# Seven batches on TensorE and one on ScalarE in the first layer's sum, Wv in four loads, the next layer's statistics moved

**Profile.** How to read it: one execution, slowest core, us unless ns; L and a number is a source line. 1 busy time by engine, 2 the same in 40 slices (tenths; PEclk the granted TensorE clock), 3 DMA queues, 4 the chain that set the end, 5 groups by cost and what they waited for, 6 DMA issues and landing times.

```text
span 1986.4 us, 23643 instructions; the slowest of 8 cores (1970.3 to 1986.4 us)
## 1 busy us (share of the span) xinstructions
PE 1687.0 (85%) x8330; PEld 801.6 (40%) x8330; DVE 885.1 (45%) x1699; ACT 691.1 (35%) x1051; POOL 196.4 (10%) x272
## 2 busy tenths in 40 slices
PE   1999999681399996898999999999999995289997
PEld 0444444230244442444554444444444442144443
DVE  3788888387421115436442432442222346611222
ACT  4788887047412223410323221340001110722112
POOL 2212121020301004000000000000000000300002
PEclk8999999895599997999999999999999998589999
DMA  9776773385227729920010010571044322173445
GB/s 277 217 233 203 221 217 123 66 147 105 86 43 128 127 53 205 246 48 1 1 44 22 22 43 1 104 135 27 1 70 85 58 43 53 43 233 64 85 85 85
DMA packets 69425, 201.14 MB, mean 101 GB/s; under 512 B 4606, under 2 KB 4670, under 8 KB 69312
## 3 DMA queue, kind: packets, MB, share of 16 engines
q0 software_dynamic: 40960, 94.76, 26.7%
q1 hardware_dynamic: 28352, 104.88, 16.5%
HBM read 228.97 MB, written 33.59 MB: 132 GB/s over the span
## 4 chain that ended last, share of the span: by engine, by line
PE 78%; DMA 7%; DVE 7%; issue 4%; ACT 2%; DVEq 1%; POOL 0%; ACTq 0%; another core or an unknown queue 0%; SPq 0%; POOLq 0%
PE v_h1ps L971 11%; PE v_h2ps L983 10%; PE yps L478 10%; PE mlp_a L1653 6%; PE mlp_a L1641 5%; PE ab_bank L1488 5%; PE ab_bank L1526 3%; PE mlp_a L1667 3%; PE ab_bank L1439 3%; PE mlp_r L1667 3%; PE ab_big L1413 3%; PE qps L499 3%; PE ab_bank L1432 3%; PE ab_bank L1382 3%; PE ab_bank L1501 2%
## 5 line engine op out<-in xcount | busy, mean ns | idle before, releaser
L478 PE MATMUL yps<-ring,diag 128*128 128x512 f32 x512 | 225.9, 599 | 12.1 <-POOL diag L374 12.1
L971 PE MATMUL v_h1ps<-m_sel_fm,m_w 128*128 128x512 bf16 x1024 | 222.5, 379 | 0.0
L983 PE MATMUL v_h2ps<-m_w,m_h1q 128*128 128x512 bf16 x1024 | 222.3, 379 | 0.0
L918 ACT ACTIVATE m_h1q<-v_h1ps,fb_s 128x512 bf16<-128x512 f32 x128 | 87.8, 687 | 294.4 <-PE v_h1ps L971 294.4
L891 DVE TENSOR_TENSOR m_acc<-v_h2ps,m_acc 128x512 f32<-128x512 f32 x96 | 66.3, 691 | 262.0 <-PE v_h2ps L983 262.0
L547 DVE SCALAR_TENSOR_TENSOR scr_v<-ring,wvs_bc 128x1024 bf16<-128x1024 f32 x128 | 152.6, 1211 | 0.6 <-issue 0.6
L971 PEld LDWEIGHTS v_h1ps<-m_sel_fm,m_w 128*128 128x128 bf16 x1024 | 100.3, 98 | 120.4 <-issue 0.3
L983 PEld LDWEIGHTS v_h2ps<-m_w,m_h1q 128*128 128x128 bf16 x1024 | 100.1, 98 | 120.9
L478 PEld LDWEIGHTS yps<-ring,diag 128*128 128x128 f32 x512 | 96.9, 192 | 128.8 <-issue 128.8
L1625 ACT ACTIVATE gate_prod<-mlp_a 128x512 bf16<-128x512 f32 x64 | 38.2, 597 | 273.8 <-PE mlp_a L1641 273.6
L1641 PE MATMUL mlp_a<-xln_fm,wg_buf 128*128 128x512 bf16 x512 | 113.8, 383 | 2.6 <-ACT gate_prod L1625 2.6
(11 more groups left out here) (263 smaller groups left out, 2251.4 us busy)
## 6 DMA issues: line engine op xcount, KB each, us to landing
ring<-x_all SPq DMA_DIRECT2D x64, 1024.0 KB, 6.8
m_w<-fW POOLq DMA_DIRECT2D x16, 2048.0 KB, 14.4
x_tok<-x_all POOLq DMA_DIRECT2D x16, 512.0 KB, 7.8
y_dram<-x_tok SPq DMA_DIRECT2D x4, 2048.0 KB, 26.6
x_tok<-y_dram SPq DMA_DIRECT2D x16, 512.0 KB, 4.4
x_tok<-y_dram POOLq DMA_DIRECT2D x16, 512.0 KB, 6.0
out<-x_tok SPq DMA_DIRECT2D x4, 2048.0 KB, 21.1
m_sel_tok<-sel_dram SPq DMA_DIRECT2D x8, 514.0 KB, 6.0
```

The lines of the kernel that those rows point to most:

```text
L478: ii = t.matmul(yps[tt % 2][:, h * 512:(h + 1) * 512], lhsT=diag_of(n), rhs=x_tile(n)[:, h * 512:(h + 1) * 512], start=(n % B == 0), stop= ...
L918: s.activation(out=h1q[:, ft * D + h * 512:ft * D + (h + 1) * 512], in_=h1ps[n % 4][:, :], func=AF.Gelu_apprx_tanh, bias=fb1_s[:, q * 8 + ...
L971: ii = t.matmul(h1ps[n % 4][:, :], lhsT=w1[:, dt * D + ft * P:dt * D + (ft + 1) * P], rhs=sel_fm[:, dt * D + h * 512:dt * D + (h + 1) * 51 ...
L983: ii = t.matmul(h2ps[m % 4][:, :], lhsT=h1q[:, ff * D + rt * P:ff * D + (rt + 1) * P], rhs=w2[:, ff * D + h * 512:ff * D + (h + 1) * 512], ...
```

**Starting point.**

| | us |
|---|---|
| median of 3 runs (lowest, highest) | 1994.77 (1994.53, 1999.36) |
| the profiled execution, its own time | 1988.95 |
| its slowest core's span | 1986.4 |
| PE busy in the span | 1687.0 (85%) |
| 160 to 200 us: PE, DVE, ACT busy, of 40 us | 37.98, 33.01, 33.75 |
| eight transposes of y; DVE's copy of them | 0.61; 0.69 |
| the wait for Wk at the end of the first stage, from 361.29 us on | 18.25 |
| PE idle between the first FFN's sums and the next layer's transposes | 14.73 |

**Task.**

```python
Q = jnp.einsum('bti,id->btd', x, Wq)
K = jnp.einsum('bti,id->btd', x, Wk)
V = jnp.einsum('bti,id->btd', x, Wv)
m = jnp.einsum('btd,bt->td', K, V.sum(axis=-1))     # a sum over the 8 batches
def step(s, mt):
    s_new = gamma * s + mt
    return (s_new, s_new)
_, states = jax.lax.scan(step, jnp.zeros((D,), x.dtype), m[1:])
S = jnp.concatenate([states[:1], states], axis=0).reshape(-1, T).T
return S[None, :, :] * Q
...
# the FFN: the better-scored half of the tokens
processed = jnp.einsum('bkf,fd->bkd', gelu(jnp.einsum('bkd,df->bkf', selected, W1) + b1), W2) + b2
output = x.at[top_idx].add(weights * processed)     # then layernorm, and the next attention
```

**Modification.** Batch 7 of each tile row leaves PE: ACT scales it by its coefficient into an unused part of `x_tok` (`z_scale`), and DVE adds it when it takes y out of PSUM. PE's order changes: the second half row of the sum comes between the own row's transposes and its projection. DVE's `y_evict` moves behind the second coefficients. Wv is loaded in four pieces, split between DVE and ACT, and the first loads of x wait for the third piece. At the end of the first FFN DVE takes one pair of statistics among the sums, and the second pair and the scales behind them.

```diff
+NPE = 7
         def attn_a_sync(s):
-            for h in range(2):
+            for h in range(4):
...
+            s.wait_ge(sem('a_wv2'), at('a_wv2', 16))
             for u in range(NUNIT):
...
+                    if old % 4 == 3:
+                        s.wait_ge(sem('a_z'), at('a_z', old // 4 + 1))
...
+            def z_scale(tt):
+                n = B * tt + NPE
+                s.wait_ge(sem('a_coef'), at('a_coef', 2 * tt + 2))
+                if tt >= 2:
+                    s.wait_ge(sem('a_ysum'), at('a_ysum', tt - 1))
+                s.activation(out=z_of(tt), in_=x_tile(n), func=AF.Identity, scale=coef[:, n:n + 1]).then_inc(sem('a_z'), 1)
...
             for tt in range(NT):
                 stats(2 * tt)
+                if tt >= 1:
+                    z_scale(tt - 1)
+                if tt >= 2:
+                    q_evict(tt - 2)
                 stats(2 * tt + 1)
-                if tt >= 1:
-                    q_evict(tt - 1)
                 own_norm(tt)
...
         def attn_a_tensor(t):
...
                     n = 4 * gi + j
-                    t.wait_ge(sem('a_diag'), at('a_diag', n + 1))
+                    if n % B >= NPE:
+                        continue
+                    t.wait_ge(sem('a_diag'), at('a_diag', diag_no(n)))
...
             for tt in range(1, NT):
                 y_rows(2 * tt - 1)
+                own_transpose(tt - 1)
+                y_rows(2 * tt)
                 own_project(tt - 1)
                 y_transpose(tt - 1)
-                y_rows(2 * tt)
...
             def y_finish(tt):
...
-                    ii = v.tensor_scalar(out=y16[...], in0=yps[tt % 2][...], scalar1=nbias[:, tt:tt + 1], scalar2=None, op0=ALU.add)
+                    ii = v.scalar_tensor_tensor(out=y16[...], in0=yps[tt % 2][...], scalar=nbias[:, tt:tt + 1], in1=z_of(tt)[...], op0=ALU.add, op1=ALU.add)
...
                 tiles(2 * tt + 1)
+                coefs(2 * tt + 1)
+                mean_term(tt)
                 if tt >= 1:
                     y_evict(tt - 1)
-                coefs(2 * tt + 1)
-                mean_term(tt)
...
         def mod_vector(v):
-                if inv == 0 and m in (60, 62):
-                    norm_stats(v, (m - 60) // 2)
-            if inv == 0:
-                norm_group_roots(v, 0)
-                norm_scales(v, 0)
+                if inv == 0 and m == 61:
+                    norm_stats(v, 0)
...
         def attn_b_vector(v):
             v.tensor_copy(btw16, btw)
+            norm_stats(v, 1)
+            norm_group_roots(v, 0)
+            norm_scales(v, 0)
             h_evict(0)
```

More of the change, by code:

```diff
@@ L62 @@
     [('a_wvsum_s', 1), ('ab_xrl3', 64)],
+    [('a_wv2', 16)],
+    [('a_wv3', 16)],
     [('ab_m_hem', 16)],
@@ L80 @@
     [('a_coef', 32), ('ab_pev', 64)],
-    [('a_diag', 128), ('ab_invT', 4)],
+    [('a_diag', 112), ('ab_invT', 4)],
     [('a_ymm', 64), ('ab_invTe', 4)],
+    [('a_z', 16)],
     [('a_ysum', 16), ('ab_invA', 24)],
@@ L336, in unit_of, with z_of, diag_no, ymm_no @@
             return n // 2
+        def z_of(tt):
+            return x_tok[:, (NT - 2 + tt % 2) * D:(NT - 1 + tt % 2) * D]
+        def diag_no(n):
+            return n // B * NPE + n % B + 1
+        def ymm_no(u):
+            return u // 4 * 4 + u % 4 + 1
         def diag_of(n):
@@ L343, in attn_a_sync @@
             s.dma_start(out=upd_dram.ap()[0:1, :], in_=cD['zrow']).then_inc(sem('zrow'), 16)
-            for h in range(2):
-                s.dma_start(out=wv32[:, 4 * h * D:4 * (h + 1) * D].rearrange('p (k n) -> p k n', k=4),
-                            in_=wD['aWv'].rearrange('(k p) n -> p k n', p=P)[:, 4 * h:4 * h + 4, :]).then_inc(sem(f'a_wv{h}'), 16)
+            for h in range(4):
+                s.dma_start(out=wv32[:, 2 * h * D:2 * (h + 1) * D].rearrange('p (k n) -> p k n', k=2),
+                            in_=wD['aWv'].rearrange('(k p) n -> p k n', p=P)[:, 2 * h:2 * h + 2, :]).then_inc(sem(f'a_wv{h}'), 16)
+            s.wait_ge(sem('a_wv2'), at('a_wv2', 16))
             for u in range(NUNIT):
@@ L349, in attn_a_sync @@
                     old = u - NSLOT
-                    s.wait_ge(sem('a_ymm'), at('a_ymm', old + 1))
+                    s.wait_ge(sem('a_ymm'), at('a_ymm', ymm_no(old)))
+                    if old % 4 == 3:
+                        s.wait_ge(sem('a_z'), at('a_z', old // 4 + 1))
                     if old % 4 == 0:
@@ L371, in attn_a_gpsimd @@
                     n = 4 * gi + j
+                    if n % B >= NPE:
+                        continue
                     if gi >= 2 and j % 2 == 0:
-                        g.wait_ge(sem('a_ymm'), at('a_ymm', unit_of(n - B) + 1))
+                        g.wait_ge(sem('a_ymm'), at('a_ymm', ymm_no(unit_of(n - B))))
                     g.tensor_scalar(out=diag_of(n), in0=cS['ident32'][:, :], scalar1=coef[:, n:n + 1], scalar2=1.0,
@@ L426, in own_norm @@
                              bias=onmr[:, tt:tt + 1]).then_inc(sem('a_ownln'), 1)
+            def z_scale(tt):
[4 more added lines that the diff above has]
+                s.activation(out=z_of(tt), in_=x_tile(n), func=AF.Identity, scale=coef[:, n:n + 1]).then_inc(sem('a_z'), 1)
             def q_evict(tt):
                 s.wait_ge(sem('a_qmm'), at('a_qmm', tt + 1))
+                if tt >= NT - 2:
+                    s.wait_ge(sem('a_ysum'), at('a_ysum', tt + 1))
                 for h in range(2):
@@ L433, in q_evict @@
                 ii.then_inc(sem('a_qev'), 1)
-            s.wait_ge(sem('a_wv1'), at('a_wv1', 16))
-            for dt in range(4, ND):
-                if dt == ND - 1:
+            for k, dt in enumerate((2, 3, 6, 7)):
+                if dt % 2 == 0:
+                    s.wait_ge(sem(f'a_wv{dt // 2}'), at(f'a_wv{dt // 2}', 16))
+                if k == 3:
                     s.drain()
-                ii = s.activation(out=scr_s[:, dt % 3 * D:(dt % 3 + 1) * D], in_=wv32[:, dt * D:(dt + 1) * D], func=AF.Identity,
+                ii = s.activation(out=scr_s[:, k % 3 * D:(k % 3 + 1) * D], in_=wv32[:, dt * D:(dt + 1) * D], func=AF.Identity,
                                   accum_out=wvs_col[:, dt:dt + 1])
@@ L443, in attn_a_scalar @@
                 stats(2 * tt)
+                if tt >= 1:
+                    z_scale(tt - 1)
+                if tt >= 2:
+                    q_evict(tt - 2)
                 stats(2 * tt + 1)
-                if tt >= 1:
-                    q_evict(tt - 1)
                 own_norm(tt)
+            z_scale(NT - 1)
+            q_evict(NT - 2)
             q_evict(NT - 1)
@@ L475, in y_rows, with own_transpose @@
                     n = 4 * gi + j
-                    t.wait_ge(sem('a_diag'), at('a_diag', n + 1))
+                    if n % B >= NPE:
+                        continue
+                    t.wait_ge(sem('a_diag'), at('a_diag', diag_no(n)))
                     for h in range(2):
                         ii = t.matmul(yps[tt % 2][:, h * 512:(h + 1) * 512], lhsT=diag_of(n),
-                                      rhs=x_tile(n)[:, h * 512:(h + 1) * 512], start=(n % B == 0), stop=(n % B == B - 1))
-                    if j % 2 == 1:
+                                      rhs=x_tile(n)[:, h * 512:(h + 1) * 512], start=(n % B == 0), stop=(n % B == NPE - 1))
+                    if j % 2 == 1 or n % B == NPE - 1:
                         ii.then_inc(sem('a_ymm'), 1)
-            def own_project(tt):
+            def own_transpose(tt):
                 t.wait_ge(sem('a_ownln'), at('a_ownln', tt + 1))
@@ L490, in own_project @@
                 ii.then_inc(sem('a_owntr'), 1)
+            def own_project(tt):
                 if tt == 0:
@@ L515, in attn_a_tensor @@
                 y_rows(2 * tt - 1)
+                own_transpose(tt - 1)
+                y_rows(2 * tt)
                 own_project(tt - 1)
                 y_transpose(tt - 1)
-                y_rows(2 * tt)
             y_rows(2 * NT - 1)
+            own_transpose(NT - 1)
             own_project(NT - 1)
@@ L536, in attn_a_vector @@
         def attn_a_vector(v):
-            v.wait_ge(sem('a_wv0'), at('a_wv0', 16))
-            for dt in range(4):
+            for dt in (0, 1, 4, 5):
+                if dt % 2 == 0:
+                    v.wait_ge(sem(f'a_wv{dt // 2}'), at(f'a_wv{dt // 2}', 16))
                 ii = v.tensor_reduce(out=wvs_col[:, dt:dt + 1], in_=wv32[:, dt * D:(dt + 1) * D], axis=AX, op=ALU.add)
@@ L584, in y_finish @@
             def y_finish(tt):
-                v.wait_ge(sem('a_ymm'), at('a_ymm', 4 * (tt + 1)))
+                v.wait_ge(sem('a_ymm'), at('a_ymm', ymm_no(4 * tt + 3)))
+                v.wait_ge(sem('a_z'), at('a_z', tt + 1))
                 if tt >= 1:
@@ L589, in y_finish @@
                 for h in range(2):
-                    ii = v.tensor_scalar(out=y16[:, h * 512:(h + 1) * 512], in0=yps[tt % 2][:, h * 512:(h + 1) * 512],
-                                         scalar1=nbias[:, tt:tt + 1], scalar2=None, op0=ALU.add)
```

(5 more changed lines are left out.)

**Outcome.** Run time stayed within half a per cent, up by 0.41%.

The changed kernel takes 2006.23 us (median), the kernel before 1994.77 us: a ratio of 1.0041 with a 95% interval of 1.0024 to 1.0059. It is slower by 0.41%, about 8 us, where 1982 us had been forecast. The profiled execution took 2006.23 us, its slowest core's span is 2004.6 us.

The account below looks back on a forecast made before the run. The prediction took PE to bound the old first stage and a ring of waits the new one; 9 us from that stage's start and end and 3 us at the FFN's end gave 1982 us, range 1969 to 1990.

Parts of the forecast that it names:

- The ring: First stage: one row's coefficients, half a row of products, own projection, transposes of y, DVE's next dots; about 19.6 us a row.
- idle time of PE: First stage, each tile row: PE becomes idle for some 3 us, and the row gains nothing, perhaps loses 0.3.
- The two ends of the first stage: Start and end of the first stage: together 9 us gained, after the ring gives some 3 to 4 us back.
- Wv ahead of x: Start of the first stage: loading Wv first brings PE's steady pace some 8 us forward, own projection near 61 us instead of 67.
- PE's lag at the end of the stage: End of the first stage: the lag of PE behind the coefficients disappears, about 4 us.
- The load of Wq: Start of the first stage: issued at 36.27 us, landing 30.38 us later, it starts PE's steady pace; some 8 us sooner.
- The FFN's end: Last sum no longer behind DVE's 6.48 us wait for gathered rows; last update leaves about 8 us earlier, 3 us counted.
- a ring of 20.4 us with a late start and 1998 us: First stage, strongest way to no gain: 20.4 us a row, Wq landing as late as before, about 1998 us.
- A time slower by over 0.3%: Whole kernel: slower by over 0.3%, chance 0.05; within 0.3%, 0.16; faster by over 0.3%, 0.79.

**Why the prediction was wrong.**

**The main cause.** The new order let TensorE go idle for 2.78 us in every tile row, and at the end of that idle time its clock fell to half (1.2 GHz) nine to eleven times per core in the first stage. The products that then ran slowly stand on a ring of waits from one row's coefficients to the next row's, so the loss goes straight into the time: sixteen products took 8.80 us instead of 7.11, and a row 21.13 us instead of 19.44. With the idle time filled by 40 transposes that nothing reads, and everything else as changed, the falls were gone but for one on one core, the row took 19.43 us on every core, the stage's last own projection ended at 353.6 us instead of 368.0, and the kernel took 1987.13 us instead of 2006.23. Against the kernel before that is a ratio of 0.9957 instead of 1.0041, some 17 us, twice the 8 us by which the changed kernel lost.

**The ring was foreseen, and its size was right.** The prediction said that the half row of products now stands ahead of the own projection and the transposes of y, which DVE must copy before the next row's dots, so that a row would take 19.6 us and gain nothing. It took 19.43 to 19.44 wherever the clock was full. With PE's old order put back the ring was open: a row took 17.59 us, the kernel 1974.48.

**The step that failed: idle time of PE was priced at nothing.** "PE becomes idle for some 3 us, and the row gains nothing, perhaps loses 0.3" took the durations of the full clock for a kernel whose PE would idle nearly three times as long per row as before (1.01 us). The idle time came as foreseen, 2.78 us, but the clock fell with it, and the mean row from the second to the fifteenth own projection was 20.5 to 20.8 us, 1.1 to 1.4 more than the ring's 19.43. With all eight batches left on PE in the same order, PE idled 1.06 us a row, the clock never fell in these rows and the kernel took 1985.76 us: taking work off PE is what made it slower, because the work taken off was only replaced by waiting.

**The two ends of the first stage gained less than was counted.** The prediction counted 9 us: 8 for Wv ahead of x, 4 for PE's lag at the end of the stage, less 3 to 4 for the ring. The 8 us do not fit its own forecast that the own projection would begin at 61 us instead of 67; with these 6 us the sum would have been 6 to 7. The load of Wq, which was to bring the gain, was issued 5 us sooner but landed only 2.3 us sooner (medians of the cores), and the first own projection came 1.0 us sooner (64.7 instead of 65.7). On core 1 a load of x was awaited there that was issued at 23.16 us and took 29.58 us to land: x had been put behind Wv, and the wait moved from one load to the other. On the slowest core it was not so. There only products stood ahead of that projection: in the new order it comes sixteen products later, which makes it a poor mark of the start. The half row of products that follows it in both orders began 6.1 us sooner (70.3 instead of 76.4). At full clock, start and end together were worth 4.0 to 5.7 us: the last own projection ended at 355.3 us with eight batches on PE and at 353.6 with the idle time filled, instead of 359.3. So without the falls of the clock, too, the kernel would not have come down to the 1982 us forecast; these two took 1985.76 and 1987.13.

**The FFN's end gave a part and lost it again.** The next layer's first transpose came 2.4 us sooner after the FFN's last product (11.7 instead of 14.1 us), where 3 us had been forecast; in the four other kernels with the moved statistics it was 1.0 to 2.2 us. DVE's wait for the gathered rows was not gone, it only moved behind the last sum (5.61 us on core 1). But from there to the V projection 90.6 us passed instead of 85.4. In this stretch PE stood still for 1.6 to 4.1 us behind a burst of 128 one-column products, and its clock was at half for 25.7 us instead of 20.1 (means of the cores). With the moved statistics alone the stretch took 86.5 us without a standstill, and the kernel 0.9977 of the time before (0.9951 to 1.0003). So most of the loss there belongs to the change as a whole, not to the statistics. That the standstill waited for instructions is likely, since it ended 2.3 to 2.6 us after a packet of an instruction queue on every core, but not shown.

**The range was too narrow on the slow side.** The way to a slower time that was named, a ring of 20.4 us with a late start and 1998 us, was near in size, but this was luck: the row grew by a slower clock and not by a longer ring. A time slower by over 0.3% was given a chance of 0.05.

**What to carry to other kernels.**

Before taking work off an engine, follow the waits of the new order round once: if they close a ring as long as the old row, the relief turns into idle time. For TensorE that idle time has a price of its own, since the products behind it may run at half clock (here 8.80 us instead of 7.11); look at the granted clock of the stretch after every change of order, and change the order before moving work. Here the change with PE's old order was worth 1.3%, and with the new order it cost 0.4%.

**What the runs showed of the hardware.**

- The clock fell at the end of idle gaps of 2.78 us that came once in a row of 19.4 us; it stayed full with gaps of 1.06 and of 0.54 us in rows of the same length. With the gaps of 2.78 us it fell in some rows and not in others of the same program.
- PE stood still for 1.6 to 4.1 us on all eight cores at a place for which the profile shows no releaser, just behind 128 one-column products that took 3.34 us. On the slowest core the standstill began at 859.5 us, a packet of an instruction queue was moved at 859.9 us, and PE went on at 862.5. Such packets come 69 times on that core, so one of them there shows little by itself. With the 40 added transposes per row it lay earlier in the program, and with all eight batches on PE it was gone but for 0.85 us on one core.
